# Score operands of attention heads on 64 partitions, two heads above two others

### What does this kernel compute?

```python
Q = _split_heads(query @ W_q.T + b_q)      # 16 heads of 16
K = _split_heads(key @ W_k.T + b_k)
V = _split_heads(value @ W_v.T + b_v)
scores = jnp.einsum('bhqd,bhkd->bhqk', Q, K) / jnp.sqrt(jnp.float32(D_K))
probs = jax.nn.softmax(scores, axis=-1)
attn = jnp.einsum('bhqk,bhkd->bhqd', probs, V)
return attn @ W_o.T + b_o
```

### What does the change do?

The stacked operands of a head take 48 rows (50 with the two rows of the maximum) where they took 64 rows, zeroed up to 96, and two more. The tiles hold two heads on partitions 0 to 63 and the other two on 64 to 127. The order of the heads within a group alternates between the halves, and since the second score product of a step is 27 steps ahead, the two products of a step lie on opposite halves. A group is loaded with eight transfers instead of four, the maxima with four instead of two, and the memsets of zeros go; the loads of the first groups wait for the memsets of ones.

```diff
-STACK = 4 * DH
-FULL = 96
-ROWS = FULL + 2
+STRIP = 64
+TERM_ROWS = 3 * DH
+ROWS = TERM_ROWS + 2
...
-    q_st = [sb(f"q_stack{g}", [P, GH, S], F32R) for g in range(NG)]
-    k_st = [sb(f"k_stack{g}", [P, GH, S], F32R) for g in range(NG)]
+    q_st = [sb(f"q_stack{g}", [P, GH // 2, S], F32R) for g in range(NG)]
+    k_st = [sb(f"k_stack{g}", [P, GH // 2, S], F32R) for g in range(NG)]
...
+    def strip(head, rows):
+
+        return slice(STRIP * (head // 2), STRIP * (head // 2) + rows), head % 2
+
+    def head_of(turn):
+
+        return 2 * (turn % 2) + turn // 2
...
-                for half in range(2):
-                    sp.dma_start(q_st[g][32 * half:32 * half + 32, :, :].rearrange("p h s -> p (h s)").bitcast(F32),
-                                 q).then_inc(s["stack_in"], 16)
-                for part in range(2):
-                    k = m["k_scr"][bass.ds(b, 1), g, part].rearrange("o d h s -> (o d) (h s)")
-                    sp.dma_start(k_st[g][32 * part:32 * part + 32, :, :].rearrange("p h s -> p (h s)").bitcast(F32),
-                                 k.unsqueeze(0).broadcast_to([2, DH, GH * S])).then_inc(s["stack_in"], 16)
+                if isinstance(n, int) and n < NG:
+                    sp.wait_ge(s["zeroed_pool"], 2 * (n + 1))
+                for j in range(2):
+                    at = STRIP * j
+                    flat = lambda st, lo, rows: st[g][at + lo:at + lo + rows, :, :].rearrange("p h s -> p (h s)").bitcast(F32)
+                    q = m["q_scr"][bass.ds(b, 1), g, :, :, 2 * j:2 * j + 2].rearrange("o a d n s -> (o a d) (n s)")
+                    sp.dma_start(flat(q_st, 0, 2 * DH), q).then_inc(s["stack_in"], 16)
+                    sp.dma_start(flat(q_st, 2 * DH, DH), q[0:DH]).then_inc(s["stack_in"], 16)
+                    k = [m["k_scr"][bass.ds(b, 1), g, part, :, 2 * j:2 * j + 2].rearrange("o d n s -> (o d) (n s)")
+                         for part in range(2)]
+                    sp.dma_start(flat(k_st, 0, 2 * DH), k[0].unsqueeze(0).broadcast_to([2, DH, GH // 2 * S]))\
+                        .then_inc(s["stack_in"], 16)
+                    sp.dma_start(flat(k_st, 2 * DH, DH), k[1]).then_inc(s["stack_in"], 16)
...
-                    nc.tensor.matmul(s2[st % 2], k_st[g][0:ROWS, head, kc * P:(kc + 1) * P], q_st[g][0:ROWS, head, :],
+                    at, slot = strip(head, ROWS)
+                    nc.tensor.matmul(s2[st % 2], k_st[g][at, slot, kc * P:(kc + 1) * P], q_st[g][at, slot, :],
                                      start=True, stop=True).then_inc(s["s2_full"], 1)
...
-                    g, head, tile = ahead // 16 % NG, ahead % 16 // 4, ahead % 4
+                    g, tile, head = ahead // 16 % NG, ahead % 16 // 4, head_of(ahead % 4)
...
-                    nc.tensor.matmul(s1[st % 2], q_st[g][0:FULL, head, tile * P:(tile + 1) * P], k_st[g][0:FULL, head, :],
+                    at, slot = strip(head, TERM_ROWS)
+                    nc.tensor.matmul(s1[st % 2], q_st[g][at, slot, tile * P:(tile + 1) * P], k_st[g][at, slot, :],
                                      start=True, stop=True).then_inc(s["s1_full"], 1)
```

More of the change, by code:

```diff
@@ L1250 @@
 LEAD = 27
+STACK_IN = 8 * 16
 SHARED = {2: "T3", 4: "A0", 7: "A1", 9: "M1", 21: "M2", 23: "X0", 26: "X1", 31: "T0", 39: "M3", 46: "T1", 54: "M4",
@@ L1388, in long_index, with ones_of_keys @@
         return len(LONG) * batch + (LAST_LONG if is_last(batch) else LONG).index(job)
[L1390 to L1394, removed]
+    def strip(head, rows):
+        return slice(STRIP * (head // 2), STRIP * (head // 2) + rows), head % 2
+    def head_of(turn):
+        return 2 * (turn % 2) + turn // 2
+    def ones_of_keys(engine, g, half):
+        return engine.memset(k_st[g][STRIP * half + 32:STRIP * half + 64, :, :].bitcast(F32), 1.0)
     with nc.Block() as block:
@@ L1403, in load @@
                 n = NG * b + g
-                wait(sp, s["stack_in"], 64 * n)
+                wait(sp, s["stack_in"], STACK_IN * n)
                 if not isinstance(n, int):
@@ L1409, in load @@
                     settled(sp, s["passed_sp"])
-                q = m["q_scr"][bass.ds(b, 1), g].rearrange("o a d h s -> (o a d) (h s)")
-                for half in range(2):
-                    sp.dma_start(q_st[g][32 * half:32 * half + 32, :, :].rearrange("p h s -> p (h s)").bitcast(F32),
-                                 q).then_inc(s["stack_in"], 16)
-                for part in range(2):
-                    k = m["k_scr"][bass.ds(b, 1), g, part].rearrange("o d h s -> (o d) (h s)")
-                    sp.dma_start(k_st[g][32 * part:32 * part + 32, :, :].rearrange("p h s -> p (h s)").bitcast(F32),
-                                 k.unsqueeze(0).broadcast_to([2, DH, GH * S])).then_inc(s["stack_in"], 16)
+                if isinstance(n, int) and n < NG:
[11 more added lines that the diff above has]
+                    sp.dma_start(flat(k_st, 2 * DH, DH), k[1]).then_inc(s["stack_in"], 16)
             def load_values(b, g):
@@ L1433, in shift @@
                 sp.wait_ge(s["shared_free"], shared_index("M" + str(g if g else NG), b if g else b - 1) + 1)
[L1434 to L1437, removed]
+                for n, part in enumerate((shift_hi, shift_lo)):
+                    for j in range(2):
+                        row = STRIP * j + TERM_ROWS + n
+                        sp.dma_start(q_st[g][row:row + 1, :, :].bitcast(F32), part[2 * j:2 * j + 2, :].bitcast(F32))\
+                            .then_inc(s["shift_in"], 16)
             def group(b, g):
@@ L1475, in step @@
                 if attends(b):
-                    kc, head = st % 16 // 4, st % 4
+                    kc, head = st % 16 // 4, head_of(st % 4)
                     act.wait_ge(s["s2_full"], n + 1)
@@ L1492, in step @@
                     if job[0] == "M":
-                        wait(act, s["shift_in"], 32 * (NG * b + c))
+                        wait(act, s["shift_in"], 64 * (NG * b + c))
                         nc.scalar.activation(shift_hi[:, :], shared[0:GH, :], ACT.Identity).then_inc(s["shared_hi"], 1)
@@ L1532, in _ @@
             chain = Chain(dve, s["chain"])
-            zero_keys(nc.vector, 0).then_inc(s["zeroed"], 1)
             def start_state():
@@ L1555, in step @@
                     ahead = st + LEAD
-                    head, tile = ahead % 16 // 4, ahead % 4
+                    tile, head = ahead % 16 // 4, head_of(ahead % 4)
                     dve.wait_ge(s["s1_full"], STEPS * b + ahead + 1)
@@ L1627, in _ @@
             for g in range(NG):
[L1628 to L1634, removed]
+                for half in range(2):
+                    ones_of_keys(nc.gpsimd, g, half).then_inc(s["zeroed_pool"], 1)
+            pool.wait_ge(s["zeroed_pool"], 2 * NG)
             pool.wait_ge(s["const_done"], 1)
@@ L1669, in step @@
                 if attends(b):
-                    g, kc, head = st // 16, st % 16 // 4, st % 4
-                    if isinstance(b, int) and n == 0:
-                        pe.wait_ge(s["zeroed_pool"], 1)
+                    g, kc, head = st // 16, st % 16 // 4, head_of(st % 4)
                     if st % 16 == 0:
-                        pe.wait_ge(s["shift_in"], 32 * (NG * b + g + 1))
+                        pe.wait_ge(s["shift_in"], 64 * (NG * b + g + 1))
                     wait(pe, s["exp_done"], n - 1)
-                    nc.tensor.matmul(s2[st % 2], k_st[g][0:ROWS, head, kc * P:(kc + 1) * P], q_st[g][0:ROWS, head, :],
+                    at, slot = strip(head, ROWS)
+                    nc.tensor.matmul(s2[st % 2], k_st[g][at, slot, kc * P:(kc + 1) * P], q_st[g][at, slot, :],
                                      start=True, stop=True).then_inc(s["s2_full"], 1)
@@ L1680, in step @@
                     ahead = st + LEAD
-                    g, head, tile = ahead // 16 % NG, ahead % 16 // 4, ahead % 4
+                    g, tile, head = ahead // 16 % NG, ahead % 16 // 4, head_of(ahead % 4)
                     if ahead % 16 == 0:
[L1683 to L1687, removed]
+                        pe.wait_ge(s["stack_in"], STACK_IN * (NG * b + ahead // 16 + 1))
                     wait(pe, s["max_done"], STEPS * b + ahead - 1)
-                    nc.tensor.matmul(s1[st % 2], q_st[g][0:FULL, head, tile * P:(tile + 1) * P], k_st[g][0:FULL, head, :],
+                    at, slot = strip(head, TERM_ROWS)
+                    nc.tensor.matmul(s1[st % 2], q_st[g][at, slot, tile * P:(tile + 1) * P], k_st[g][at, slot, :],
                                      start=True, stop=True).then_inc(s["s1_full"], 1)
```

### What does the profiler show before the change?

How to read it: one execution, slowest core, us unless ns; L and a number is a source line. 1 busy time by engine, 2 the same in 40 slices (tenths; PEclk the granted TensorE clock), 3 DMA queues, 4 the chain that set the end, 5 groups by cost and what they waited for, 6 DMA issues and landing times. The chain is left out here.

```text
span 1316.2 us, 19887 instructions
## 1 busy us (share of the span) xinstructions
PE 1039.3 (79%) x5497; PEld 684.0 (52%) x5504; DVE 877.2 (67%) x1705; ACT 683.8 (52%) x1150; POOL 261.5 (20%) x307
## 2 busy tenths in 40 slices
PE   1899999962554676506999999999999999999880
PEld 0688877851221344302445666656566565665570
DVE  5578888884895655306778677686766768675226
ACT  4355656542664554100665556665665656656422
POOL 3125554441110554242000000010000101001013
PEclk9999999995896767655999999999999999999985
DMA  6533333310100012223222222222221221210007
GB/s 193 181 102 101 107 121 119 96 46 8 32 24 12 22 64 65 67 74 92 82 79 65 78 66 65 74 66 65 73 80 51 86 63 55 86 44 18 0 9 235
DMA packets 79691, 97.61 MB, mean 74 GB/s; under 512 B 39328, under 2 KB 60704, under 8 KB 75552
## 3 DMA queue, kind: packets, MB, share of 16 engines
q1 hardware_dynamic: 74208, 91.25, 23.0%
q10 hardware_dynamic: 5440, 5.83, 1.3%
HBM read 66.40 MB, written 30.15 MB: 73 GB/s over the span
## 5 line engine op out<-in xcount | busy, mean ns | idle before, releaser
L1558 DVE TENSOR_REDUCE heads_minus_max<-banks 128x1 f32<-128x512 f32 x512 | 342.4, 687 | 179.4 <-PE banks L1689 177.0
L1480 ACT ACTIVATE heads_prob<-banks 128x512 f32<-128x512 f32 x512 | 293.1, 595 | 194.9 <-PE banks L1677 184.6
L1689 PE MATMUL banks<-heads_k_stack,heads_q_stack 96*128 96x512 f32 x512 | 216.3, 427 | 41.6 <-DMA heads_k_stack<-k_scratch 37.4
L1677 PE MATMUL banks<-heads_q_stack,heads_k_stack 98*128 98x512 f32 x512 | 220.9, 433 | 9.0 <-DMA heads_q_stack<-heads_shift_lo 7.7
L1677 PEld LDWEIGHTS banks<-heads_q_stack,heads_k_stack 98*128 98x128 f32 x512 | 96.7, 189 | 121.6 <-ACT heads_prob L1480 93.0
L1689 PEld LDWEIGHTS banks<-heads_k_stack,heads_q_stack 96*128 96x128 f32 x512 | 100.3, 196 | 73.7 <-DMA heads_k_stack<-k_scratch 38.6
L1702 PE MATMUL banks<-heads_prob,heads_values 128*32 128x512 f32 x1024 | 137.2, 608 | 1.2 <-ACT heads_prob L1480 0.4
L1648 POOL TENSOR_TENSOR heads_var_eps<-heads_mv,heads_eps_c 128x4 f32<-128x4 f32 x8 | 1.6, 201 | 558.1 <-DVE heads_mv L1619 558.1
L1661 PE MATMUL banks<-heads_x_parts,weights 128*128 128x512 f32 x288 | 86.0, 411 | 2.5 <-DVE heads_x_parts L1577 2.5
L1661 PE MATMUL banks<-c_parts,weights 128*128 128x512 f32 x288 | 84.8, 407 | 0.0
L980 PE MATMUL banks<-ffn_up_xqT,gate_up 128*128 128x512 bf16 (+1 forms) x185 | 48.9, 408 | 22.2 <-ACT ffn_up_xqT L871 16.6
(11 more groups left out here) (233 smaller groups left out, 1737.9 us busy)
## 6 DMA issues: line engine op xcount, KB each, us to landing
heads_q_stack<-q_scratch SPq DMA_DIRECT2D x64, 256.0 KB
heads_k_stack<-k_scratch SPq DMA_DIRECT2D x64, 256.0 KB
mask_in<-in_mask SPq DMA_DIRECT2D x8, 1024.0 KB, 5.5
k_scratch<-attend_k SPq DMA_DIRECT2D x64, 128.0 KB
q_scratch<-ffn_down_q SPq DMA_DIRECT2D x64, 128.0 KB
v_scratch<-attend_v SPq DMA_DIRECT2D x32, 168.0 KB, 6.2
heads_values<-v_scratch SPq DMA_DIRECT2D x32, 168.0 KB, 12.6
ctx_in<-in_ctxT SPq DMA_DIRECT2D x8, 512.0 KB, 6.3
```

The source lines that it names most:

```text
L1480: nc.scalar.activation(prob[:, kc % 2, head, :], s2[st % 2], ACT.Exp, scale=0.25).then_inc(s["exp_done"], 1)
L1558: nc.vector.tensor_reduce(minus_max[:, ahead // 16 % 2, tile, head:head + 1], s1[st % 2], AX_X, ALU.max, negate=True).then_inc(s["max_done ...
L1677: nc.tensor.matmul(s2[st % 2], k_st[g][0:ROWS, head, kc * P:(kc + 1) * P], q_st[g][0:ROWS, head, :], start=True, stop=True).then_inc(s["s2 ...
L1689: nc.tensor.matmul(s1[st % 2], q_st[g][0:FULL, head, tile * P:(tile + 1) * P], k_st[g][0:FULL, head, :], start=True, stop=True).then_inc(s ...
```

### How fast was the old version?

| | before |
| --- | --- |
| median of 3 runs | 1315.19 us (1314.17 to 1315.61) |
| span of the profiled execution | 1316.2 us |
| TensorE matmul, weight load busy | 1039.3 us (79%), 684.0 us (52%) |
| VectorE busy | 877.2 us (67%) |
| ScalarE busy | 683.8 us (52%) |
| GpSimd busy | 261.5 us (20%) |

### Did it help?

The kernel needs nearly the same time, 0.38% more.

The changed kernel took 1323.78 us, the median of 20 runs (1311.59 to 1333.65), beside 1316.43 us for the kernel before in 20 runs (1314.08 to 1320.78). The ratio is 1.0038, 95% interval 1.0019 to 1.0056: slower by about 0.4%, with a wider spread. The ratio leaves out the slowest run of the changed kernel, which was disturbed, and so is not quite that of the two medians. The span of the profiled execution is 1321.9 us, its own time 1323.74 us.

What follows compares the result with a forecast made beforehand. It took TensorE, busy 98.6 of 100 us, as the bound: 9.2 us saved less 7.5 paid, 1.7 us a batch, 14 us over eight, plus some 3 us at the start, giving 1298 us, between 1262 and 1340.

Steps and rivals of the forecast that it cites:

- TensorE sets the pace: Where the change acts, TensorE, busy 98.6 of 100 us, was to set the time, until VectorE, at 71%, becomes the limit.
- The pair saves 0.12 us after other work and 0.23 us after bare steps: Score products on opposite halves were to overlap: 50 x 0.12 + 14 x 0.23 = 9.2 us saved a batch.
- A round trip between 64 and 128 rows costs 0.22 us: Switching price taken from the earlier down projection: 34 new round trips at 0.22, 7.5 us paid a batch.
- The batch sum: Over the 64 steps of a batch, 9.2 us saved less 7.5 us paid was to leave 1.7 us won.
- Eight such batches: The 1.7 us won in a batch was to come in all eight batches, 14 us.
- Smaller loads win 3 us at the start: Stack loads shrinking from 1 MB to 0.77 MB a group were to win some 3 us while the stage starts up.
- The other side: 1375 us, or 1335 if a third of the credit comes: Strongest contrary case: no overlap, every switch paid, 60 us, about 1375 at worst, 1335 with a third; chance of slower 0.35.

### Why was the prediction wrong?

The main cause: laying two score products on opposite halves makes them run at the same time, as hoped, and saves 0.23 us in each step where other work follows. But TensorE now has products on half its rows (64-row products) between products on all 128, and each round trip between the two costs 0.40 us where nothing covers it, so about as much is paid as is saved. A steady batch (64 steps with the clock at 2.4 GHz throughout) went only from 79.73 to 79.05 us. With the switches left and the overlap taken from all but the bare steps (those with nothing but score products), by putting both products on one half, such a batch took 87.43 us and the kernel 1423.5; with 107 more round trips put in, the kernel took 1354.3 us instead of 1323.8, 0.29 us for each. What turned the small gain into a loss lay, in the profiled run, at the two ends. The last scores have no partner and pay for every switch: 4.2 us more. And the first batch took 6.6 us more, with the clock at 1.2 GHz until 662 us instead of 629; the same layout with the clock up from 625 us took 9.2 us less for that batch.

I had forecast 1298 us, 1262 to 1340, with 0.57 for faster. The time lies in the range and the direction was wrong. The step that failed is the sum: 9.2 us saved less 7.5 paid, so 1.7 us a batch, taken eight times, 14 us. A steady batch gave 0.7 us, not 1.7; the last scores, where nothing overlaps, cost 4.2 us; and the clock, taken as unchanged, rose later and cost the first batch 6.6 us. Step by step:

- *TensorE sets the pace.* Right. It was busy 98.6 of 100 us before and 98.0 after.
- *The pair saves 0.12 us after other work and 0.23 us after bare steps.* Both sizes were wrong. After other work the second product was to trail by a weight load, 0.11 us. Both products start together (903.31 and 903.32 us), and a step with gate products lasts 1.32 us with two score products and 1.33 us, in the last scores, with one: the whole 0.23 us is saved. Where pairs follow each other the saving is smaller than a whole product: a bare step went from 0.47 to 0.34 us, 0.13 less. The Trainium skill, page "TensorE: Matmul & The Clock Gate", section "Why this matters for your kernels", says that products on distinct row groups run concurrently and start at most 4 ns apart; the trace agrees, with 3 or 4 ns in 49 of the 64 steps of a batch.
- *A round trip between 64 and 128 rows costs 0.22 us.* Too small for these products. It costs 0.40 us where nothing can overlap (a step of the last scores, 0.93 to 1.33 us) and 0.39 us around an inserted product of four columns. Five round trips a batch removed took 0.36 us of TensorE's busy time each, though the batch grew shorter by only 0.18 each, set against the same reordering of the kernel before; the rest went into new waits. The Trainium skill, page "TensorEngine Tiling (Array Packing)", section "Key Properties", says that changing the tiling mode drains TensorE. The trace agrees in that the loads stand idle on both sides of a pair, 0.25 and 0.36 us. I had the 0.22 us from the down projection, and for its products it was read rightly. There too the idle lies on both sides, though the timeline merges the second one away: 0.21 us ahead of the 64-row load, and 0.12 us ahead of the next, here without any busy weight load (stretch, length, busy us of weight loads, clock, DMA):

```profile
526.23:526.32 0.09, 0.09 (x1) 1.00 0.35 137
526.32:526.44 0.12, 0.00 (x1) 1.00 0.27 102
```

  The mistake was to carry the price over. One thing that is larger around the scores in the same proportion is the weight load: 0.09 to 0.10 us in the down projection (bf16), 0.18 to 0.19 us around the scores (f32). Two loads with nothing to hide them come to 0.19 and 0.37 us, near the 0.21 and 0.40 of a round trip. That fits, but no run tried it.
- *The batch sum.* In the 50 steps after other work two errors cancelled, and that was luck: with 23 new round trips among them they were to gain 50 x 0.12 - 23 x 0.22 = 0.9 us a batch, and gained 1.1. What is missing in the steady batch lies in the 14 steps after bare ones, which hold the other 11 new round trips: they were to gain 14 x 0.23 - 11 x 0.22 = 0.8 us and lost 0.4. Together 0.7 us a batch and not 1.7.
- *Eight such batches.* Six batches gave back 1.4 us where 6 x 1.7 = 10 were to come: 4 by the steady batch, and most of that was lost again, about 2 us of it in the two batches in which the clock fell. In the last 27 steps there is no second product to overlap with and every switch is paid: +4.2 us. This could be counted from the code.
- *Smaller loads win 3 us at the start.* About right in size: the first score product starts at 591.15 us instead of 593.43, the first cut of the recurrence's state 3.5 us earlier. That the loads did it was not tried by itself.
- *The other side: 1375 us, or 1335 if a third of the credit comes.* The second figure does not add up: a third of 8 x 9.2 = 74 us leaves 1350.
- *Left out: the clock.* In the profiled run it rose at 662 us instead of 629, and fell to 1.2 GHz for 3.4 us at 717 and at 960 us; the kernel before kept 2.4 GHz from 629 to 1251 us. A batch with such a fall took 80.64 us instead of 79.05. Time goes with the clock from run to run: five runs of the changed kernel with a mean clock of 0.885 to 0.890 took 1325.2 to 1329.2 us, four with 0.899 to 0.901 took 1311.6 to 1318.7, and the best of them lies below every run of the kernel before (1314.1 at the lowest). All five traces of kernels with the halved layout show falls in the steady part; of three with full-height operands two show none, and the third, with seven products moved ahead, one of 3.4 us at 686 us. But two of the five traces with the halved layout have the clock up at 625 and 630 us, as early as the kernel before, each with one fall soon after. That the layout brings the falls is likely from this and not shown by an experiment of its own.

### What carries over to other kernels?

Products on opposite halves of the rows do run at once, but count the neighbours: what matters is how often the kernel goes from half-height to full-height products and back, about 0.4 us a time here, against 0.23 us saved by a pair of 512 columns. Pairs that follow each other kept a gain, 0.13 us a step here; a single pair between full-height gate products loses, 1.17 to 1.32 us a step. A kernel whose products all have half the height was not tried. Take the price of a switch from products of the same kind: 0.21 us in the down projection did not hold for the scores. When regrouping work to save switches, see what the work was covering: a product between the scores and the probability products hid the exponent, and moved away it left 0.45 us of waiting.

### What did the runs show of the hardware?

- A round trip between 64-row and 128-row products costs the same 0.4 us with one product of four columns on the 128-row side (0.39 us) as with three of 512 columns (0.40 us): around the scores it is a price by the switch and not by the work. In the down projection, with bf16 products of 256 columns, it is 0.21 us.
- The granted clock can stay at 1.2 GHz while the profile calls TensorE over 90% busy: 640 to 660 us of the kernel after at 94%. With the score products on half the rows and one after the other it stayed there until 701 us.
- The clock is not the same from run to run. In the changed kernel it rose to 2.4 GHz at 662 us, and with five products of a batch held back, almost the same work up to there, at 625 us. The runs of the changed kernel that the ratio counts lie 18 us apart, those of the kernel before 7 us.
